# The keys of an attention layer in five equal blocks of 118, all transposed by the DMA

### What is the reference?

```
xn, ln = layernorm(ctx), layernorm(latents)      # 77 and 512 tokens of a sequence
q = ln @ Wq + bq
k, v = split(concat([xn, ln]) @ Wkv + bkv)       # 589 keys
attn = softmax(q @ k.T / sqrt(128))              # per head: 512 x 589
x = x + tanh(g_xattn) * (attn @ v @ Wo + bo)
z = layernorm(x)
x = x + tanh(g_ffn) * (shared(z) + sum over the top 2 of 8 experts of w * expert(z))
```

### Which lines change?

The 589 keys of a sequence, latents first and then context, are cut in five blocks: four of 118 and one of 117. A block lies in the first 118 places of its 128 in `halves`; the other ten are set to zero once at the start. The probabilities lie 590 to a row and no longer 640. The transposing DMA takes all five blocks of both halves, and `pt` grows from eight block rows to ten. The transposes of the context on TensorE, ScalarE's copy, the buffer `pt_c` and the semaphores `ctx_turned` and `ctx_kept` are gone. A tile is weighed in five steps of 128 queries each; before, it was four such steps a tile and one step of 512 queries a head. The values are computed in the same blocks. Shortened:

```diff
@@ -22,7 +22,9 @@
 TILES = BATCH * QT
 KEYS = SEQ + CTX
 KT = QT + 1
-PADDED = KT * P
+KB = 118
+PADDED = KT * KB
+ABREAST = 1
 HI_POOL, HI_ACT = (0, 1, 2), [3]
 UNITS = BATCH * HEADS
...
@@ -140,9 +142,7 @@
         scaled = sb("scaled", [P, 2 * QT])
         halves = sb("halves", [P, 2, QT, KT, 2, P], F16)
-        pt = sb("pt", [P, 2, 2 * QT, SEQ], F16)
-        pt_c = sb("pt_c", [CTX, 2, 2, SEQ], F16)
-        ident_h = sb("ident_h", [P, P], F16)
+        pt = sb("pt", [P, 2, 2 * KT, SEQ], F16)
         wo = pt[:, 1, :, :].rearrange("p k q -> p (k q)")[:, 0:2 * INNER].bitcast(F32).rearrange("p (h o) -> p h o", o=P)
         w_s = sb("w_s", [P, W_BLOCKS + W_SLOTS, 2, INTER], F16)
...
@@ -233,7 +232,7 @@
                 elif u == 1 and t == 0:
                     sp.wait_ge(sums_ready, 1)
                 sp.dma_start_transpose(pt[:, p, :, t * P:(t + 1) * P],
-                                       halves[:, p, t, 0:QT, :, :].rearrange("q k a c -> q (k a c)")).then_inc(landed[p][t], 16)
+                                       halves[:, p, t, :, :, :].rearrange("q k a c -> q (k a c)")).then_inc(landed[p][t], 16)
             for u in range(UNITS):
                 for t in range(QT):
...
@@ -264,7 +263,7 @@
             pool.affine_select(out=ident[:, :], in_=ident[:, :], compare_op=ALU.not_equal, fill=1.0, base=0,
                                pattern=[[-1, P]], channel_multiplier=1).then_inc(pool_step, 1)
             pool.wait_ge(pool_step, 3)
-            pool.tensor_copy(ident_h[:, :], ident[:, :]).then_inc(consts, 1)
+            pool.memset(halves[:, :, :, :, :, KB:].rearrange("q p t k a c -> q (p t k a) c"), 0.0).then_inc(consts, 1)
             steps = [3]
...
@@ -295,8 +294,7 @@
                     pool.wait_ge(scaled_ready, u + 1)
                 if u > 1:
                     pool.wait_ge(landed[p][t], u // 2 * 16)
-                    pool.wait_ge(ctx_turned, u - 1)
-                pool.tensor_scalar(halves[:, p, t, :, 0, :], probs[:, p, t, :, :], scaled[:, p * QT + t:p * QT + t + 1], 1.0,
+                pool.tensor_scalar(halves[:, p, t, :, 0, 0:KB], probs[:, p, t, :, :], scaled[:, p * QT + t:p * QT + t + 1], 1.0,
                                    ALU.mult, ALU.mult).then_inc(hi_pool, 1)
             def ln_factors(b):
...
@@ -440,16 +438,8 @@
                 act.wait_ge(scaled_ready, u + 1)
                 if not isinstance(u, int) or u > 1:
                     act.wait_ge(landed[p][t], pair_of(u) * 16)
-                    act.wait_ge(ctx_turned, u - 1)
-                act.activation(halves[:, p, t, :, 0, :], probs[:, p, t, :, :], ACT.Copy,
+                act.activation(halves[:, p, t, :, 0, 0:KB], probs[:, p, t, :, :], ACT.Copy,
                                scale=scaled[:, p * QT + t:p * QT + t + 1]).then_inc(hi_act, 1)
-
-            def keep_context(u, p):
-
-                act.wait_ge(ctx_turned, u + 1)
-                act.wait_ge(weighed, u * QT)
-                act.activation(pt_c[:, p, :, :].rearrange("k a q -> k (a q)"), ps_t[0][0:CTX, :].bitcast(F16),
-                               ACT.Copy).then_inc(ctx_kept, 1)
             def weights_high(c):
...
@@ -677,8 +665,8 @@
                 done, order = (hi_pool, HI_POOL) if t in HI_POOL else (hi_act, HI_ACT)
                 dve.wait_ge(done, u * len(order) + order.index(t) + 1)
-                dve.scalar_tensor_tensor(halves[:, p, t, :, 1, :], probs[:, p, t, :, :], scaled[:, p * QT + t:p * QT + t + 1],
-                                         halves[:, p, t, :, 0, :], ALU.mult, ALU.subtract).then_inc(lo_done, 1)
+                dve.scalar_tensor_tensor(halves[:, p, t, :, 1, 0:KB], probs[:, p, t, :, :], scaled[:, p * QT + t:p * QT + t + 1],
+                                         halves[:, p, t, :, 0, 0:KB], ALU.mult, ALU.subtract).then_inc(lo_done, 1)
             def weights_low(c):
...
@@ -1001,41 +989,22 @@
                     last = split_product(ps_s[bank][:, at:at + n], (g_hi[:, q], g_lo[:, q]), (kv_hi[:, k], kv_lo[:, k]))
                 last.then_inc(scores_ready, 1)
-            def turn_context(u, p):
-
-                pe.wait_ge(lo_done, u * QT + QT)
-                if not isinstance(u, int) or u > 0:
-                    pe.wait_ge(ctx_kept, u)
-                dst = ps_t[0][:, :].bitcast(F16)
-                for t in range(QT):
-                    for a in range(2):
-                        at = a * SEQ + t * P
-                        last = pe.transpose(dst[0:CTX, at:at + P], halves[:, p, t, QT, a, 0:CTX], ident_h[:, :])
-                last.then_inc(ctx_turned, 1)
-
             def weigh(u, p, t):
-                at, to = u * P + seq_of(u, HEADS) * (KT * INNER - INNER), seq_of(u, HEADS) * SEQ
-                if t < QT:
-                    pe.wait_ge(landed[p][t], pair_of(u) * 16 + 16)
-                    to = to + t * P
-                else:
-                    pe.wait_ge(ctx_kept, u + 1)
-                for k in range(QT) if t < QT else [QT]:
-                    v_at, dst_at = at + k * INNER, to
+                at, to = u * P + seq_of(u, HEADS) * (KT * INNER - INNER), seq_of(u, HEADS) * SEQ + t * P
+                for i in range(ABREAST):
+                    pe.wait_ge(landed[p][t + i], pair_of(u) * 16 + 16)
+                q = slice(t * P, (t + ABREAST) * P)
+                for k in range(KT):
+                    v_at, dst_at, n = at + k * INNER, to, min(KB, KEYS - k * KB)
                     if not isinstance(u, int):
                         v_at, dst_at = (pe.snap(a, min_val=0, max_val=top) for a, top in
-                                        ((v_at, V_COLS - P), (dst_at, BATCH * SEQ - (P if t < QT else SEQ))))
+                                        ((v_at, V_COLS - P), (dst_at, BATCH * SEQ - ABREAST * P)))
                     v = bass.ds(v_at, P)
-                    if t < QT:
-                        q = slice(t * P, (t + 1) * P)
-                        last = split_product(ps_o[:, bass.ds(dst_at, P)], (v_hi[:, v], v_lo[:, v]),
-                                             (pt[:, p, 2 * k, q], pt[:, p, 2 * k + 1, q]), start=False, stop=False)
-                    else:
-                        last = split_product(ps_o[:, bass.ds(dst_at, SEQ)], (v_hi[0:CTX, v], v_lo[0:CTX, v]),
-                                             (pt_c[:, p, 0, :], pt_c[:, p, 1, :]), start=False, stop=False)
-                return last
+                    last = split_product(ps_o[:, bass.ds(dst_at, ABREAST * P)], (v_hi[0:n, v], v_lo[0:n, v]),
+                                         (pt[0:n, p, 2 * k, q], pt[0:n, p, 2 * k + 1, q]), start=False, stop=False)
+                last.then_inc(weighed, 1)
             def turn(u, p, ahead=True, between=None):
...
@@ -1044,14 +1013,10 @@
                         scores(u + 2, t, t % 2, True)
                     if between:
                         between(2 * t)
-                    last = weigh(u, p, t)
-                    if t < QT - 1:
-                        last.then_inc(weighed, 1)
-                    if t == 0:
-                        turn_context(u, p)
+                    if t % ABREAST == ABREAST - 1:
+                        weigh(u, p, t + 1 - ABREAST)
                     if between:
                         between(2 * t + 1)
-                weigh(u, p, QT).then_inc(weighed, 1)
...
@@ -1061,9 +1026,9 @@
                 for s in range(2):
                     scores(0, b * 2 + s, s, False)
                     for c in range(PREP):
-                        values(b * (2 * QT) + (QUERY_JOBS + s * PREP + c), b * KEYS + (s * PREP + c) // 2 * P, P, c % 2, c)
+                        values(b * (2 * QT) + (QUERY_JOBS + s * PREP + c), b * KEYS + (s * PREP + c) // 2 * KB, KB, c % 2, c)
             for n in range(MEDIA_JOBS):
-                values(QUERY_JOBS + TOKEN_JOBS + n, n // 2 * KEYS + SEQ, CTX, n % 2, n)
+                values(QUERY_JOBS + TOKEN_JOBS + n, n // 2 * KEYS + QT * KB, KEYS - QT * KB, n % 2, n)
             for t in range(QT):
                 scores(1, t, t % 2, True)
                 if t == 1:
```

More of the change, by code:

```diff
@@ L200, in flamingo_layer @@
         hi_pool, hi_act, lo_done = sem("hi_pool"), sem("hi_act"), sem("lo_done")
-        ctx_turned, ctx_kept = sem("ctx_turned"), sem("ctx_kept")
         landed = [[sem(f"landed{p}{t}") for t in range(QT)] for p in range(2)]
@@ L482, in turn @@
                     exponentials(u + 2, 0, p)
-                keep_context(u, p)
                 if behind:
@@ L498, in _ @@
                         values_high(b * (2 * QT) + (QUERY_JOBS + s * PREP + c),
-                                    b * (KT * INNER) + ((s * PREP + c) // 2 * INNER + c % 2 * SEQ), P, c)
+                                    b * (KT * INNER) + ((s * PREP + c) // 2 * INNER + c % 2 * SEQ), KB, c)
                         if (s, c) in ((0, 2), (1, 2)):
@@ L503, in _ @@
                 at = (n // 2 * KT + QT) * INNER + n % 2 * SEQ
-                values_high(QUERY_JOBS + TOKEN_JOBS + n, at, CTX, n)
```

(8 more changed lines are left out.)

### Where does the old version spend its time?

How to read it: one execution, slowest core, us unless ns; L and a number is a source line. 1 busy time by engine, 2 the same in 40 slices (tenths; PEclk the granted TensorE clock), 3 DMA queues, 4 the chain that set the end, 5 groups by cost and what they waited for, 6 DMA issues and landing times.

```text
span 246.3 us, 6603 instructions
## 1 busy us (share of the span) xinstructions
PE 231.8 (94%) x2212; PEld 152.9 (62%) x2212; DVE 216.9 (88%) x504; ACT 162.5 (66%) x305; POOL 93.3 (38%) x120
## 2 busy tenths in 40 slices
PE   7999999999999999999989899879999999999992
PEld 2845344656777677767757577637757566656562
DVE  2589999999999999999999988982989998878786
ACT  2489799476977777887847776554675655665651
POOL 6500000430444432344429433098665931131310
PEclk9799999999999999999999999999999999999998
DMA  6980000075566676666595559743000000100001
GB/s 225 422 368 3 1 1 0 3 170 128 130 141 145 139 170 140 141 145 134 132 170 128 132 114 144 159 100 85 4 0 3 0 0 0 45 0 0 0 1 43
DMA packets 71546, 23.81 MB, mean 97 GB/s; under 512 B 67758, under 2 KB 71015, under 8 KB 71399
## 3 DMA queue, kind: packets, MB, share of 16 engines
q1 hardware_dynamic: 71328, 23.47, 39.2%
q10 hardware_dynamic: 199, 0.09, 0.1%
HBM read 6.26 MB, written 0.52 MB: 28 GB/s over the span
## 4 chain that ended last, share of the span: by engine, by line
DVE 47%; PE 24%; issue 18%; ACT 6%; POOL 2%; DVEq 2%; ACTq 0%; POOLq 0%
DVE halves L680 15%; DVE w_att L665 11%; DVE x_tok L846 6%; DVE v_lo L823 5%; ACT g_hi L535 4%; PE ps_s L909 3%; PE ps_s L911 2%; PE ps_s L910 2%; PE ps_t L916 2%; POOL halves L299 2%; DVE w_s L688 2%; PE ps_o L909 2%; PE ps_t L909 2%; PE ps_t L911 2%; PE ps_t L910 2%
## 5 line engine op out<-in xcount | busy, mean ns | idle before, releaser
L299 POOL TENSOR_SCALAR halves<-w_att,scaled 128x640 f16<-128x640 f32 x48 | 45.0, 954 | 101.2 <-DVE scaled L674 101.2
L437 ACT ACTIVATE w_att<-w_att,shift 128x589 f32<-128x589 f32 (+1 forms) x64 | 49.9, 781 | 31.4 <-DVE w_att L665 31.3
L680 DVE SCALAR_TENSOR_TENSOR halves<-w_att,scaled,halves 128x640 f16<-128x640 f32 x64 | 58.6, 936 | 1.2 <-POOL halves L299 1.2
L665 DVE TENSOR_SCALAR_CACHE_REDUCE w_att<-ps_s 128x589 f32<-128x589 f32 (+1 forms) x64 | 48.3, 765 | 2.7 <-PE ps_s L911 2.7
L909 PE MATMUL ps_o<-pt,v_hi 128*128 128x128 f16 x256 | 47.6, 220 | 3.0 <-DMA pt<-halves 3.0
L910 PE MATMUL ps_o<-pt,v_hi 128*128 128x128 f16 x256 | 47.3, 219 | 0.0
L911 PE MATMUL ps_o<-pt,v_lo 128*128 128x128 f16 x256 | 47.3, 219 | 0.0
L909 PE MATMUL ps_s<-kv_hi,g_hi 128*128 (+2 forms) x128 | 37.0, 290 | 0.8 <-DVE w_att L665 0.8
L910 PE MATMUL ps_s<-kv_lo,g_hi 128*128 (+2 forms) x128 | 36.9, 289 | 0.0
L530 ACT ACTIVATE v_hi<-ps_s 128x512 f32<-128x512 f32 x36 | 21.5, 598 | 21.9 <-PE ps_s L911 21.8
L911 PE MATMUL ps_s<-kv_hi,g_lo 128*128 (+2 forms) x128 | 31.1, 289 | 0.0
(11 more groups left out here) (168 smaller groups left out, 492.3 us busy)
## 6 DMA issues: line engine op xcount, KB each, us to landing
w_s<-in_w_ffn SPq DMA_DIRECT2D x1, 3456.0 KB, 15.5
pt<-halves SPq DMA_TRANSPOSE x64, 2.8
x_tok<-in_x SPq DMA_DIRECT2D x2, 256.0 KB, 5.1
w_att<-in_wk_t SPq DMA_DIRECT2D x1, 512.0 KB, 5.0
w_att<-in_wq_t SPq DMA_DIRECT2D x1, 512.0 KB, 5.9
w_att<-in_wv_t SPq DMA_DIRECT2D x1, 512.0 KB, 7.0
pt<-in_L_xattn_Wo SPq DMA_DIRECT2D x1, 512.0 KB, 7.9
out<-x_tok SPq DMA_DIRECT2D x1, 256.0 KB, 2.3
```

Source lines behind the costliest of these rows:

```text
L299: pool.tensor_scalar(halves[:, p, t, :, 0, :], probs[:, p, t, :, :], scaled[:, p * QT + t:p * QT + t + 1], 1.0, ALU.mult, ALU.mult).then_i ...
L437: act.activation(e, e, ACT.Exp, scale=-1.0, bias=shift[:, c], accum_out=denom[:, c]).then_inc(exp_done, 1)
L665: dve.tensor_scalar(w_att[:, bass.ds((p * QT + t) * PADDED, KEYS)], ps_s[bank][:, 0:KEYS], -EXP_SCALE, None, ALU.mult, ALU.min, accum_out= ...
L680: dve.scalar_tensor_tensor(halves[:, p, t, :, 1, :], probs[:, p, t, :, :], scaled[:, p * QT + t:p * QT + t + 1], halves[:, p, t, :, 0, :], ...
```

### What were the times without the change?

| what | value |
|---|---|
| time, median of 3 runs | 248.37 us (248.37 to 248.52) |
| the profiled execution, its own time | 248.11 us |
| its span in the trace | 246.3 us |
| busy: TensorE matmul | 231.8 us, 94% |
| busy: VectorE | 216.9 us, 88% |
| busy: ScalarE | 162.5 us, 66% |
| busy: GpSimd | 93.3 us, 38% |
| DMA engines, mean busy share by its main queue | 39.2% |
| transposes `pt<-halves`, count, issue to landing | 64, median 2.8 us |
| chain that ended last: VectorE low halves, maxima | 15%, 11% of the span |

### Did it help?

The kernel now needs 2.8% more time.

| what | before | after |
|---|---|---|
| time, median of 4 runs | 248.37 us | 255.26 us (253.79 to 257.0) |
| ratio to before, 95% interval | | 1.0279 [1.0206, 1.0352] |
| the profiled execution, its span | 248.11, 246.3 us | 257.0, 255.2 us |

The change costs 6.9 us. The profiled execution is the slowest of the four; part of its length is a lower TensorE clock late in the attention, told of at the end.

A forecast was written before the change was run, and what follows sets the result against it. The prediction took VectorE to set the pace while heads are worked through. From 248.4 us it took 4.0 for shorter low halves and 0.5 for fewer VectorE stalls, and added 0.4 for DMA: 244.3 us, range 242.0 to 247.4.

The forecast's parts named there:

- VectorE's work shrinks by 52 to 73 ns a low half, 3.3 to 4.7 us in all: Low halves of 936 ns, 640 to 590 elements: 73 ns by share, 52 from 765 ns for 589 elements; 4.0 us counted.
- VectorE alone sets the pace, since it is busy 19.90 us of 20: From 100 to 120 us, while heads are worked through: the chain of waits runs nearly all on VectorE.
- Most landings have a microsecond or more of slack; 0.4 us was charged: Transposes in the attention: later landings mostly absorbed by slack, adding 0.4 us, mostly at the last heads.
- Landing would take 3.1 to 3.5 us: Each transpose, carrying ten blocks instead of eight, would land after 3.1 to 3.5 us instead of 2.8.
- The DMA engines would be about 0.85 busy: Busy share of the DMA engines would rise from 0.68 to about 0.85 with ten blocks a transpose.
- TensorE: 0.49 us of transposes gone, context product unchanged, ScalarE's copy gone: Per head: eight transposes (0.49 us) gone, context product 0.65 to 0.66 us, copy of 1.0 us gone; 0.5 us counted overall.
- The way to slower: TensorE waits for the last landing of each head, 0.5 us a head, 7 us: Transposes queue on fuller DMA engines; 0.5 us on 14 heads gives about 250.9 us; slower had chance 0.07.
- a saving of 4.5: The 4.5 us saved that the slower case set against its 7 us of TensorE waits.
- the 4.1 us forecast: The whole kernel's predicted gain, from 248.4 to 244.3 us; faster had chance 0.88.

### Why was the prediction wrong?

The prediction was 244.3 us, faster than before; the measured time is 255.3 us against 248.4. The main cause of the slowdown is an address. The smaller probabilities buffer moved `halves` and `pt`, the source and destination of the transposing DMA, from a multiple of 512 bytes to one 64 bytes short of it. Transposes then ran at about 210 GB/s instead of 290. With 64 unused bytes put ahead of `halves`, the changed kernel took 247.0 us (ratio 0.9945 [0.9913, 0.9978]; median of all ten executions 248.7) instead of 255.3. The kernel before, shifted to the same residue by 448 unused bytes, took 254.5 instead of 248.4 (1.0241 [1.0179, 1.0302]).

The late transposes cost time through a ring of waits: the low half of a head's first tile is transposed, TensorE weighs that tile and only then computes the scores of the second, VectorE takes their maximum and makes the next head's first low half. When TensorE issued the scores one tile ahead of the weighing, the changed kernel took 243.4 us, 12 less, with every transpose as slow as before.

The Trainium skill, "DMA: Bandwidth & Descriptors", section "How a descriptor splits into AXI transactions", says that a transaction must start at a 256-byte boundary, so the first one of a descriptor that starts elsewhere begins at the boundary below, and the unused bytes cost time as well. They don't show the transactions, and from 116.5 to 117.7 us of the changed kernel a transfer with the same addresses ran at about 290 GB/s, which a fixed price for each piece does not explain.

Point by point:

- **VectorE's work shrinks by 52 to 73 ns a low half, 3.3 to 4.7 us in all.** The size was a little high: 936 to 888 ns, 48 ns, 3.1 us over 64, where the sum took 4.0. (The 52 ns do not follow from the row they were said to come from: 50 of 589 elements of 765 ns are 65.) That the saving lies nearly all on the path was wrong for the kernel as it stands. It comes out once the ring is opened: with scores issued a tile ahead, the kernel took 245.6 us without the change and 243.4 us with it, 2.2 us apart, though the transposes of the second were still misaligned. VectorE's turn for a head was then 7.27 us and 6.99 us in the middle of the attention.
- **VectorE alone sets the pace, since it is busy 19.90 us of 20.** Half right, and this is the reading to learn from. In the middle its own work does take the whole turn: 7.27 us a head, and still 7.27 us when the scores are issued one tile ahead. But it does not set the pace alone, as the ring of waits was just as long, 7.23 us, so that less work for VectorE brings nothing and a later landing costs at once. And outside the middle VectorE did wait: the same order of the scores made the unchanged kernel 2.7 us faster, nearly all of it in the second turn and the last two.
- **Most landings have a microsecond or more of slack; 0.4 us was charged.** This step failed, and it alone turns the sign. The landing of tile 0 of each head had no slack. It landed 0.36 us, the hand-over, before TensorE used it. Landing 0.75 us later, less 0.23 that TensorE's shorter path gave back, lengthened a round from 7.23 to 7.75 us. Five turns in the middle grew by 0.52 us each, all of the first fourteen by 3.8 us together, and the last by 4.8 us, in which VectorE waited 3.76 us for scores and TensorE's clock was low (0.57 from 155 to 160 us). That is the profiled execution, the slowest of four; how the others share it out is not known. The low clock is not needed for the loss: the kernel before at the shifted addresses took 254.5 us with mean clocks of 0.984 to 1.000, and its last turn grew by only 1.0 us.
- **Landing would take 3.1 to 3.5 us.** The measured 3.5 lies in the range, but for a reason that the prediction did not have. Ten blocks at the full rate land after 3.1 us, with the aligned changed kernel as with the kernel before carrying ten blocks; the rest is alignment. With two more blocks alone the kernel before took 251.5 us (1.0122 [1.0079, 1.0165]).
- **The DMA engines would be about 0.85 busy.** They were 1.00, as each transfer took longer than its bytes explain. It was not their load that cost: at 1.02 in the reordered kernel, VectorE worked 31.83 of 32 us.
- **TensorE: 0.49 us of transposes gone, context product unchanged, ScalarE's copy gone.** The transposes and the copy are gone, and TensorE's narrow steps do start 0.055 us apart where nothing is waited for. After a wait for a landing, though, one block's three products take 0.24 us and not 0.165: the five of tile 0 took 1.30 us, from 83.31 to 84.61. The ring gave up 0.49 us of transposes and took in one more block.
- **The way to slower: TensorE waits for the last landing of each head, 0.5 us a head, 7 us.** Later landings were the right mechanism, but it is the first landing of a head that closes the ring, and the lateness came from the addresses more than from fuller engines. The price of 0.5 us fits the turns in the middle; that 14 times this is near the measured loss is luck, as the turns did not all grow so. The 7 us were also set against a saving of 4.5 that the same lateness takes away.

Aligned, the change was worth 1.4 us by the ratio, a third of the 4.1 us forecast, and nothing by the median of all ten executions. The rest most likely goes into the ring as well, by the 0.3 us that two more blocks add to each landing; the turns in the middle took 7.35 us there, and 6.99 with the ring open.

What stays open: whether the source's or the destination's address matters, and which residues are bad. Both buffers moved together, with everything allocated behind them, and only two residues were run.

### What carries over to other kernels?

When a change resizes one buffer, look at where it leaves the ones behind it. If a DMA's rate in GB/s falls on its plateau, suspect addresses as well as load, and test with a pad that changes nothing else. An engine that is busy nearly all the time does not prove that it alone sets the pace: add up the ring from one head's buffer to the next one's, transfer latency included, and compare it with the engine's work. If both are equal, making one shorter gains nothing, and making the other longer costs in full. Before a price per round is multiplied by the number of rounds, look whether the rounds in the trace all changed by it: here the product came out right and the rounds did not. The cheapest cure was the order of instructions: independent work put ahead of a wait for a landing was worth 12 us here with every transfer left as slow as it was.

### What did the hardware show that was not expected?

- 64 bytes of address offset took the plateau of a transposing DMA from 290 to about 210 GB/s and the whole kernel from 247.0 to 255.3 us.
- Misaligned transfers were not always slow. In the changed kernel, a few transfers behind a gap ran at about 290 GB/s in spite of their addresses, as from 116.5 to 117.7 us here (DMA view, 116 to 118 us, 0.05 us a slice). Why was not tested.

```profile
GB/s 10 5 10 10 5 10 5 10 5 15 169 312 256 323 261 312 266 307 292 282 312 261 317 217 431 276 261 292 246 297 256 323 261 118 20 5 10 10 10 10
```

- TensorE's clock fell behind a stretch of waits. In the profiled execution of after (windows of 5 us, clock in the third column from the end), TensorE was busy only 2.99 of 5 us, and in the next stretch the granted clock was 0.57, which is 1.2 GHz for most of it; it had stayed at 1.00 there in the kernel before. The mean clock was 0.972 in this execution of 257.0 us, and 0.986 in the fastest, of 253.79 us; but an execution of 254.41 us had 0.973, so the mean clock does not order the times. No run here takes the waits away alone, so that they caused the low clock is not shown.

```profile
150.00:155.00 5.00, 2.99 (x38) 2.13 (x36) 4.80 (x12) 2.28 (x7) 0.67 (x1) 1.00 1.14 136
155.00:160.00 5.00, 5.00 (x41) 4.16 (x39) 1.33 (x3) 2.02 (x4) 1.57 (x3) 0.57 0.70 140
```
